# Sums of the rotated queries all on VectorE in each group's first unit, and output and value projections paired in one unit

**Trace summary.** How to read it: one execution, slowest core, us unless ns; L and a number is a source line. 1 busy time by engine, 2 the same in 40 slices (tenths; PEclk the granted TensorE clock), 3 DMA queues, 4 the chain that set the end, 5 groups by cost and what they waited for, 6 DMA issues and landing times.

```text
span 1140.9 us, 21240 instructions
## 1 busy us (share of the span) xinstructions
PE 1058.2 (93%) x6960; PEld 667.2 (58%) x6960; DVE 814.3 (71%) x1982; ACT 559.5 (49%) x821; POOL 786.1 (69%) x445
## 2 busy tenths in 40 slices
PE   3989997798999899989999999989998999899997
PEld 3889995445656455655564556555655565555453
DVE  7999988668666766676667666776677767767533
ACT  4645544554454445444544454445444544445544
POOL 3456635677777667776777677767776777678764
PEclk9999999799999899999999999999999999899999
DMA  5553226242124212421242124212422241212100
GB/s 197 171 163 104 101 91 187 66 112 57 38 57 130 75 39 56 130 74 38 56 130 74 38 56 129 57 55 56 111 65 66 56 111 56 74 38 56 39 2 19
DMA packets 61830, 92.05 MB, mean 81 GB/s; under 512 B 23234, under 2 KB 41028, under 8 KB 61260
## 3 DMA queue, kind: packets, MB, share of 16 engines
q1 hardware_dynamic: 61772, 91.37, 28.3%
HBM read 47.57 MB, written 16.78 MB: 56 GB/s over the span
## 4 chain that ended last, share of the span: by engine, by line
PE 65%; DVE 7%; issue 4%; ACT 3%; POOL 2%; DMA 1%; SPq 1%; DVEq 0%; ACTq 0%; POOLq 0%
PE a_bank_s L1375 17%; PE a_bank_o L1398 17%; PE a_bank_f L1298 9%; PE a_bank_f L110 7%; PE a_bank_d L1411 5%; PE a_bank_m L1344 5%; PE a_bank_s L1385 5%; DVE a_scanned L1158 3%; PE a_bank_f L1286 2%; DVE kept_work L1128 2%; ACT kept_qs L1080 1%; DVE kept_work L1122 1%; PE a_bank_d L1353 1%; DVE a_qsin L1123 1%; DMA kept_xT<-scratch_xt 1%
## 5 line engine op out<-in xcount | busy, mean ns | idle before, releaser
L1158 DVE CUSTOM_DVE_ANT_0 a_scanned<-a_bank_m,a_alibi 128x512 bf16<-128x512 f32 x502 | 326.2, 687 | 237.2 <-PE a_bank_m L1344 234.9
L1080 ACT ACTIVATE kept_qs<-a_bank_s 128x1024 f32<-128x1024 f32 x256 | 262.2, 1024 | 325.6 <-PE a_bank_s L1385 302.8
L970 POOL TENSOR_TENSOR a_psum<-a_psum,kept_qs 128x1024 f32<-128x1024 f32 x126 | 301.2, 2390 | 16.2 <-ACT kept_qs L1080 9.4
L966 POOL TENSOR_TENSOR a_psum<-kept_qs 128x1024 f32<-128x1024 f32 x64 | 153.2, 2393 | 212.2 <-ACT kept_qs L1080 107.4
L1375 PE MATMUL a_bank_s<-a_q,a_k 64*128 64x512 f32 x1536 | 244.3, 423 | 22.6 <-ACT kept_qs L1080 21.5
L1398 PE MATMUL a_bank_o<-kept_qs,a_v 128*64 128x512 f32 x1024 | 255.8, 615 | 1.5 <-ACT kept_outs L1034 1.3
L1375 PEld LDWEIGHTS a_bank_s<-a_q,a_k 64*128 64x128 f32 x1536 | 128.8, 186 | 146.4 <-issue 66.5
L1398 PEld LDWEIGHTS a_bank_o<-kept_qs,a_v 128*64 128x64 f32 x1024 | 63.9, 138 | 123.7 <-issue 110.5
L1344 PE MATMUL a_bank_m<-a_k,a_q 64*128 64x512 f32 x502 | 103.1, 405 | 6.3 <-DVE a_mx L1158 5.7
L1385 PE MATMUL a_bank_s<-a_qrow,a_krow 64*128 64x512 f32 x512 | 102.3, 395 | 0.0
L955 POOL TENSOR_TENSOR a_ol<-kept_outs,a_oh 128x512 fp32r<-128x512 f32 x64 | 82.8, 1294 | 14.8 <-ACT a_oh L1051 14.6
(11 more groups left out here) (201 smaller groups left out, 1762.3 us busy)
## 6 DMA issues: line engine op xcount, KB each, us to landing
a_alibi<-in_alibi SPq DMA_DIRECT2D x32, 512.0 KB, 3.9
kept_work<-a_qsin SPq DMA_DIRECT2D x124, 128.0 KB, 2.3
kept_xT<-scratch_xt SPq DMA_DIRECT2D x16, 512.0 KB, 5.7
kept_xT<-scratch_xt SPq DMA_DIRECT2D x32, 256.0 KB, 6.3
kept_qs<-in_x SPq DMA_DIRECT2D x8, 512.0 KB, 4.1
scratch_xt<-kept_outs SPq DMA_DIRECT2D x8, 512.0 KB, 4.6
scratch_xt<-xTl SPq DMA_DIRECT2D x8, 512.0 KB, 5.3
scratch_res<-kept_acc SPq DMA_DIRECT2D x8, 512.0 KB, 3.2
```

Source lines behind the costliest of these rows:

```text
L966: pool.tensor_tensor(psum[:], p[:, 0], p[:, 1], ALU.add).then_inc(psum_done, 1)
L970: pool.tensor_tensor(psum[:], psum[:], p[:, kt], ALU.add).then_inc(psum_done, 1)
L1080: act.activation(p[:, kt], bank_s[:], ACT.Exp).then_inc(exp_done, 1)
L1158: dve.tensor_tensor_reduce(out=scanned[:, j], in0=bank[:, j], in1=alibi[:, g % 2, i // TT, j], scale=1.0, scalar=LOWEST, op0=ALU.add, op1= ...
```

**Old kernel.**

- median of 3 runs: 1146.71 us (1145.35 to 1148.35)
- profiled execution: 1142.72 us, span 1140.9 us
- granted TensorE clock, mean: 0.979
- TensorE busy: 1058.2 us (93%)
- VectorE busy: 814.3 us (71%)
- GpSimd busy: 786.1 us (69%)
- ScalarE busy: 559.5 us (49%)

**Task.**

```python
xn = _layernorm(x, axis=-1)
# attention on xn
q = (x @ Wq).reshape(b, l, H, HD).transpose(0, 2, 1, 3)
k = (x @ Wk).reshape(b, l, KV, HD).transpose(0, 2, 1, 3)
v = (x @ Wv).reshape(b, l, KV, HD).transpose(0, 2, 1, 3)
k = jnp.repeat(k, GROUPS, axis=1)
v = jnp.repeat(v, GROUPS, axis=1)
q = q * cos + _rotate_half(q) * sin
k = k * cos + _rotate_half(k) * sin
attn = jnp.einsum('bhqd,bhkd->bhqk', q, k) / math.sqrt(HD)
attn = attn + slopes[None, :, None, None] * rel[None, None, :, :]
attn = jax.nn.softmax(attn, axis=-1)
out = jnp.einsum('bhqk,bhkd->bhqd', attn, v)
out = out.transpose(0, 2, 1, 3).reshape(b, l, H * HD)
return out @ Wo
# the whole
x = x + attention(xn) + routed_ffn(xn)
```

**Modification.** GpSimd gives its half of `sum_queries` and `sum_keys` to VectorE, which now makes both query sums of a group in unit 0, and the second key sum in unit 0 of group 3. ScalarE's rounding of the queries is in units 1 and 2 of every group. TensorE makes output parts 0 and 1 both in unit 7 of even groups (they were in 6 and 7), parts 2 and 3 both in unit 0 of odd groups (they were in 0 and 1), and both halves of the values in unit 6 of group 3 (they were in 5 and 6). VectorE's additions follow, and in group 2 both `turn_queries` are in unit 5. At the start of the stage the projection of group 1's queries comes whole before the maxima, the values one unit earlier, the sums after the first negation, one memset of GpSimd waits for VectorE's first copies, and the low rows of the first maxima are placed by ScalarE's queue.

```diff
--- before.py
+++ after.py
@@ -856,7 +856,8 @@
 
         def place_max(f, g):
 
-            for row, src, ready in ((ROW_MAX, nmh, neg_hi), (ROW_MAX + 1, nml, neg_lo)):
+            rows = ((ROW_MAX, nmh, neg_hi), (ROW_MAX + 1, nml, neg_lo))
+            for row, src, ready in rows[:1] if isinstance(f, int) and f == 0 else rows:
                 sp.wait_ge(ready, f + 1)
                 for j in range(2):
                     at = j * HD + row
@@ -923,6 +924,7 @@
     @block.gpsimd
     def _(pool):
         pool.memset(mx[:], 0.0).then_inc(mem_set, 1)
+        pool.wait_ge(hi_set, 3)
         pool.memset(krow[:].bitcast(F32), 0.0).then_inc(mem_set, 1)
         for g in range(KV):
             pool.memset(qrow[:, g].bitcast(F32), 0.0).then_inc(mem_set, 1)
@@ -938,17 +940,6 @@
             pool.wait_ge(k_hi, 2 * b + n + 1)
             pool.tensor_tensor(k[:, 2 + n], kcos[:, n], k[:, n].bitcast(F32),
                                ALU.subtract).then_inc(k_lo, 1)
-
-        def sum_queries(f, n):
-            pool.wait_ge(swap_in, SWAP_IN * (f + 1))
-            pool.wait_ge(q_mul, 4 * (f + 1))
-            pool.wait_ge(q_sum, 2 * f + n)
-            pool.tensor_tensor(straight[:, n], straight[:, n], swapped[:, n], ALU.subtract).then_inc(q_sum, 1)
-
-        def sum_keys(b, n):
-            pool.wait_ge(kswap_in, SWAP_IN * (b + 1))
-            pool.wait_ge(k_sum, 2 * b + n)
-            pool.tensor_tensor(kcos[:, n], kcos[:, n], kswapped[:, n], ALU.subtract).then_inc(k_sum, 1)
 
         def output_lo(r, half, slot):
             pool.wait_ge(oh_done, r + 1)
@@ -978,11 +969,7 @@
             for g in range(KV):
                 s = 4 * b + g
                 for u in range(UNITS):
-                    if u == (3 if g >= 2 else 2) and rotates(b, g):
-                        sum_queries(s + 2, 1)
-                    if u == 2 and g == 3 and not is_last(b):
-                        sum_keys(b + 1, 1)
-                    if u == (3 if g >= 2 else 2) and rotates(b, g):
+                    if u == 2 and rotates(b, g):
                         lo_queries(s + 2, (g + 2) % KV, 0)
                     if u == 4 and rotates(b, g):
                         lo_queries(s + 2, (g + 2) % KV, 1)
@@ -1050,6 +1037,14 @@
                 act.wait_ge(wo_mm, 2 * TT * b)
             act.activation(oh[:, slot], o[:, half], ACT.Copy).then_inc(oh_done, 1)
 
+        def place_low_max(f, g):
+            act.wait_ge(rows_set, 4)
+            act.wait_ge(neg_lo, f + 1)
+            for j in range(2):
+                at = j * HD + ROW_MAX + 1
+                act.dma_start(qrow[at:at + 1, g].rearrange("o m (t c) -> o (m t) c", c=P).bitcast(F32),
+                              nml[j * 2 * TT:(j + 1) * 2 * TT, :].bitcast(F32)).then_inc(max_in, 16)
+
         act.wait_ge(kept.keyrows_in, 2 * 16)
         act.wait_ge(kept.slopes_in, 2 * 16)
         act.wait_ge(mem_set, 3)
@@ -1058,6 +1053,7 @@
             act.activation(*slope_rows(j, 0), ACT.Copy).then_inc(rows_set, 1)
         for half in range(2):
             values(0, half, (bank_o, bank_d)[half])
+        place_low_max(0, 0)
         for n in range(2):
             queries_hi(1, 1, n)
         act.wait_ge(w_in, 16)
@@ -1084,13 +1080,13 @@
                         keys_hi(b + 1, 0)
                     if u == 0 and g == 0 and past(b, 1):
                         keys_hi(b, 1)
-                    if u == (2 if g >= 2 else 1) and rotates(b, g):
+                    if u == 1 and rotates(b, g):
                         queries_hi(s + 2, (g + 2) % KV, 0)
                     if u == 2 and (past(b, 1) or g > 0):
                         invert(2 * s - 1)
                     if u == (3 if g == 2 else 2) and (past(b, 1) or g > 0):
                         output_hi(2 * s - 2, 0, (2 * g - 2) % OT, *before)
-                    if u == 3 and rotates(b, g):
+                    if u == 2 and rotates(b, g):
                         queries_hi(s + 2, (g + 2) % KV, 1)
                     if u == 4 and (past(b, 1) or g > 0):
                         output_hi(2 * s - 1, 1, (2 * g - 1) % OT, *before)
@@ -1194,15 +1190,13 @@
             dve.tensor_tensor(acc[:, t], bank[:, 0:D], acc[:, t], ALU.add).then_inc(acc_done, 1)
 
         dve.wait_ge(mem_set, 1)
+        for n in range(2):
+            turn_queries(1, n)
         for i in range(UNITS):
-            if i == 2:
-                for n in range(2):
-                    turn_queries(1, n)
-            if i == UNITS - 1:
-                for n in range(2):
-                    sum_queries(1, n)
             maxima(0, 0, i, FIRST[i % 2])
         negate(0)
+        for n in range(2):
+            sum_queries(1, n)
         for i in range(UNITS - AHEAD):
             maxima(0, 1, i, FIRST[i % 2])
         for n in range(2):
@@ -1226,22 +1220,25 @@
                         add_part(g, 1)
                     if (m := max_unit(b, g, u)):
                         maxima(*m)
+                    if u == 0 and g == 3 and not is_last(b):
+                        sum_keys(b + 1, 1)
+                    if u == 0 and rotates(b, g):
+                        for n in range(2):
+                            sum_queries(s + 2, n)
                     if u in (0, 1) and g == 2 and not is_last(b):
                         turn_keys(b + 1, u)
-                    if u in (0, 1) and g % 2 == 1:
-                        add_part(g, u + 2)
-                    if u == 6 and g % 2 == 0:
+                    if u == 0 and g % 2 == 1:
+                        for t in (2, 3):
+                            add_part(g, t)
+                    if u == 7 and g % 2 == 0:
                         add_part(g, 0)
-                    n = u - (0, 0, 2, 1)[g]
-                    if n == 0 and rotates(b, g):
-                        sum_queries(s + 2, 0)
                     if u == 3 and (past(b, 1) or g > 0):
                         normalize(2 * s - 1, 1)
                     if u == 4 and g == 2 and not is_last(b):
                         sum_keys(b + 1, 0)
-                    n = u - (5 if g == 2 else 4)
-                    if n in (0, 1) and projects(b, g):
-                        turn_queries(s + 3, n)
+                    for n in range(2):
+                        if u == (5 if g == 2 else 4 + n) and projects(b, g):
+                            turn_queries(s + 3, n)
                     if u == 7:
                         normalize(2 * s, 0)
 
@@ -1411,15 +1408,11 @@
                 last = pe.matmul(bank_d[j * HD:(j + 1) * HD], ones[:], psum[:, j], start=True, stop=True)
             last.then_inc(den_mm, 1)
 
-        queries(1, 0)
+        queries(1)
         for i in range(UNITS):
             maxima(0, 0, i, FIRST[i % 2], 1)
-            if i == 1:
-                queries(1, 1)
-            if i == 2:
-                values(0, bank_o)
-            if i == 3:
-                values(1, bank_d)
+            if i in (1, 2):
+                values(i - 1, (bank_o, bank_d)[i - 1])
         after_values(0, 1)
         transpose_maxima(0, 0)
         for i in range(UNITS - AHEAD):
@@ -1485,8 +1478,9 @@
                     scores(b, g, u)
                     if (m := max_unit(b, g, u)):
                         maxima(*m)
-                    if g % 2 == 1 and u < 2:
-                        output_part(g, u + 2)
+                    if g % 2 == 1 and u == 0:
+                        for t in (2, 3):
+                            output_part(g, t)
                     if u in (2, 3) and projects(b, g):
                         if u == 2 and g == 1:
                             pe.wait_ge(xt_in, XT_IN * (b + 2))
@@ -1496,11 +1490,13 @@
                             for n in range(2):
                                 after_query(4 * b + 4, n)
                         keys(u - 6)
-                    if u in (5, 6) and g == 3 and nxt:
-                        after_query(s + 3, u - 5)
-                        values(u - 5)
-                    if u in (6, 7) and g % 2 == 0:
-                        output_part(g, u - 6)
+                    if u == 6 and g == 3 and nxt:
+                        for n in range(2):
+                            after_query(s + 3, n)
+                            values(n)
+                    if u == 7 and g % 2 == 0:
+                        for t in range(2):
+                            output_part(g, t)
                     if holds_values(b, g, u):
                         if u == 4:
                             transpose_next(b, g)
```

**Effect.** Change in run time: +0.69%.

The changed kernel takes 1155.3 us (1153.95 to 1156.6, 6 runs) against 1147.53 us in the same session; the ratio is 1.0069 with a 95% interval of 1.0048 to 1.009. It is slower by a little under 1%, most likely by 0.7%.

What follows compares the result with a forecast made beforehand. It took TensorE, busy about 96% of each stretch, to set the time in the attention stage. From 1146.7 us it subtracted 32 us removed and added 34 us for bare units: about 1148 us, range 1134 to 1163 us.

Steps and rivals of the forecast that it cites:

- Both large mechanisms: Attention stage: moved sums end group 2's long waits, some 20 us; pairing leaves 37 bare units, 34 us added.
- 37 bare units: Units left with scores and maxima only by pairing output parts (15 + 15) and values (7); 0.91 us each, 34 us.
- the long wait of group 2: Group 2, once per batch: TensorE's 2.97 us wait behind a stretched VectorE sum; some 20 us in all, expected gone.
- The slow matmuls behind the long wait: Six score matmuls after the long wait take 1.65 us against 0.96 us; 5 us in all credited as removed.
- the credit of 4 us: Start of the attention stage and maxima that VectorE delayed: 4 us credited as removed.
- The way to the other side: Bare units wait under 0.91 us, some new wait replacing old; about 1134 us; faster by over 0.3% given 0.32.
- 28 us was forecast: Sums and turns, attention stage: some 20 us of waits, 5 us of slow matmuls, 2.6 us behind turn_queries removed.

**Why the prediction was right, and its one wrong term.**

The kernel became slower by 0.69% (0.48 to 0.9%), 1155.3 us against a forecast of 1148 us with a range of 1134 to 1163 us. The main cause of the slowdown is the pairing of the output and value projections: with the pairing alone undone the changed kernel took 1119.1 us, so the pairing costs 36.2 us; the rest of the change gives back 28.1 us. Both large mechanisms were as forecast. That the sum came within 7 us owes something to luck, since the errors in its terms partly cancel.

- **The forecast that 37 bare units cost 0.91 us each, 34 us in all, on the path: right.** A unit is bare when it has no projection left, only scores and a step of the maxima. The next unit's scores can't be written until ScalarE has emptied the only score bank, about 1.2 us after the last scores end, and a bare unit has just that one step to put there. After the change TensorE waits 0.91 to 1.14 us behind each such unit, in most batches five times. The work that was moved took 1.6 us per output part and hid that wait; in its new unit it hid nothing, for there another part was already enough. The pairing alone, put into the kernel before, cost 37.9 us, and the waits for the exponential rose by 36.9 us. The waits that the forecast priced at 0.91 us are mostly 0.99 to 1.05 us, so this term was 2 to 4 us too small.

- **The forecast that the sums in unit 0 take away the long wait of group 2, 20 us and 5 us of slow matmuls: right.** In the kernel before, VectorE's sum of two SBUF operands began 0.11 us behind a 2.40 us instruction of GpSimd and took 2.84 us where 0.69 us is usual. ScalarE's program has the rounding of those queries ahead of the next exponential, which began 3.53 us after its scores were complete, and TensorE stood 2.97 us. Moving only this sum from unit 2 to unit 0 of group 2, with GpSimd's work unchanged, took the kernel to 1122.3 us, 24.9 us less. GpSimd's lighter load in the full change (737.3 against 786.1 us busy) is thus not what pays these 24.9 us.

  The Trainium skill's page "SBUF — State Buffer" (section "SBUF: two separate sides") has a rule for this: a VectorE instruction with two SBUF inputs and a GpSimd instruction that reads SBUF take turns at a shared port pair, "the other fully blocks". The trace agrees: the stretched sum ended 0.55 us after GpSimd's instruction did, and all 62 sums in the changed kernel took 682 to 693 ns.

- **The slow matmuls behind the long wait.** In the profile before, the six score matmuls took 1.65 us after the 2.97 us wait against 0.96 us after one of 0.91 us. The granted clock of that stretch of the kernel before is in this row of the windows (start:end, length, busy us of TensorE, its weight load, VectorE, ScalarE and GpSimd, then the clock):

  ```profile
  628.00:634.00 6.00, 5.91 (x25) 2.72 (x27) 4.32 (x8) 2.39 (x5) 4.84 (x3) 0.74 0.00 0
  ```

  0.74 as a mean of six microseconds says that part of it ran at 1.2 and not 2.4 GHz. It isn't sure to happen. Of the seven long waits in that trace four were followed by slow matmuls (1.65 us three times, 1.25 us once); behind the wait of 2.74 us in batch 0 and behind two of the full 2.97 us the six matmuls took 0.96 us. One of those two:

  ```profile
  745.15 0.96 PE L1375 MATMUL a_bank_s<-a_q,a_k 64*128 64x512 f32 x6 [2.97 <-ACT kept_qs L1080]
  ```

  With five waits of about 1 us per batch, the clock stays whole:

  ```profile
  350.00:1050.00 700.00, 659.64 (x4324) 388.51 (x4326) 481.20 (x1182) 335.48 (x455) 476.43 (x251) 1.00 0.27 73
  ```

  That row is of the changed kernel. It may also be why its runs lie closer together (1153.95 to 1156.6 us) than those of the kernel before (1144.48 to 1150.63 us in the same session); this is argued and not tested.

- **The step that failed: the credit of 4 us for the start of the stage and for the maxima that VectorE delayed.** Its sign was wrong. The query sums of the first projection went behind the first negation, and ScalarE issues two transfers (1.91 us) ahead of rounding those queries, so they are rounded at 204.32 us where it was 200.41 us, and TensorE's maxima of group 1 wait 3.42 us for them. The prediction gives one credit for all this and doesn't say who is queued behind the new pieces. With the start of the stage alone put back, the changed kernel took 1149.6 us, 5.7 us less; by the traces, each counted from where its attention stage began, the new start costs 2.0 us by batch 1. The waits for VectorE's maxima did not shrink (5.7 us before, 5.8 us after), and the transposes' wait for them shrank by 1.2 us, all of it in the first transpose. So a term of -4 us came out at +2 to +6 us.

- **The way to the other side, that the new waits only stand in for old ones: not so.** It rested on the transposes' wait for the maxima, 11.6 us; that wait is 10.4 us after, and apart from the first transpose its single waits are the same before and after (0.43 us, at the last two 1.3 us).

The sum, as measured: 1147.2 - 28.1 (sums, less the late start) + 36.2 (pairing) = 1155.3 us. The middle term holds 30 to 34 us of gain from the sums and turns, where 28 us was forecast, and 2 to 6 us lost at the start, where 4 us of gain was; the split rests on a difference of medians and on traces of one execution each. Against the forecast, whose terms add up to 1148.7 us, the start is thus 6 to 10 us worse and the pairing 2 us, and the sums give 2 to 6 us of it back. The sum moved alone made 24.9 us; the other 5 to 9 us match two waits that are gone, 2.6 us of the output matmuls for the turned queries and 4.8 us of the maxima for rounded keys, which showed once the long wait was gone. The moves that removed them weren't tried one by one, and for this part GpSimd's lighter load isn't ruled out.

**What to carry to other kernels.**

Where one engine fills a single bank that another must empty, small independent pieces of work are worth most when each unit has one: two pieces in one unit and none in the next cost all of the emptying that nothing else covers, here 0.9 to 1.1 us each time, though no work is added. Before moving an instruction between engines, look at which instruction it runs beside: moving one 0.69 us sum by two units brought 25 us, more than taking 49 us of work off GpSimd could be shown to bring. At the start of a stage, look at what an engine's transfers hold up: here two of them, issued ahead of a rounding, made TensorE wait 3.42 us, and 2.02 us without them. And before the times of two traces are compared deep inside a stage, compare where the stage began: here that alone differed by 3.4 us between two executions.

**What the runs showed of the hardware.**

A VectorE sum of 128x512 f32 with both operands in SBUF took 0.69 us by itself and 2.84 us when GpSimd had started a 2.40 us instruction 0.11 us earlier. Issuing two transfers took 1.91 us on ScalarE's queue and held up the rounding behind it, where SyncE issued the same two in 1.31 us. TensorE's granted clock was whole (1.00) over 700 us with five waits of about 1 us in each batch of 117 us. After six waits of 2.97 us it was whole twice and lower four times (in the case shown a mean of 0.74 over the next 6 us).
